# GpSimd's share of the weighted sum in every fourth key tile, and set-up loads in the order of need

## The diff under test

The tiles that GpSimd shares go from every second (tile 0 left out) to every fourth (tile 0 left out), from 15 to 7 of 32. Set-up loads get semaphores by use and another order; six loads move to ScalarE's queue. The modulation products are split around the projections of block 0, and the rows for its normalisation are released on their own.

```diff
-SHARED = [tile % 2 == 0 and tile > 0 for tile in range(TILES)]
+SHARED = [tile % 4 == 0 and tile > 0 for tile in range(TILES)]
...
 # SyncE
             sp.dma_start(xin[:, :, :], x_blocks[0]).then_inc(x_in, 16)
-            cload(wmod_s, wmod.rearrange("(k p) n -> p k n", p=P))
             for b in range(NB):
                 for k in range(2):
-                    cload(cT[:, k, b:b + 1], c[b:b + 1, k * P:(k + 1) * P].rearrange("b p -> p b"))
-            for dst, src in ((wq_s[:, :, :], Wq), (wk_s[:, :, :], Wk), (wv_s[:, :, :], Wv), (wo_s, Wo), (wg_s[:, :, :], Wg)):
-                cload(dst, src.rearrange("(k p) n -> p k n", p=P))
-            for dst, src, n in ((bo_r, bo, D), (gamma_r, gamma, D), (beta_r, beta, D), (bg_r[:, :], bg, NE)):
-                cload(dst, src.rearrange("(a n) -> a n", a=1).to_broadcast([P, n]))
+                    sp.dma_start(cT[:, k, b:b + 1], c[b:b + 1, k * P:(k + 1) * P].rearrange("b p -> p b"), allow_slow_non_contiguous=True).then_inc(c_in, 16)
+            sp.dma_start(wmod_s[:, :, 0:2 * D], by_rows(wmod)[:, :, 0:2 * D]).then_inc(mod_first_in, 16)
+            for dst, src in ((wq_s, Wq), (wk_s, Wk), (wv_s, Wv)):
+                sp.dma_start(dst[:, :, :], by_rows(src)).then_inc(proj_in, 16)
...
+            sp.dma_start(wmod_s[:, :, 2 * D:6 * D], by_rows(wmod)[:, :, 2 * D:6 * D]).then_inc(mod_rest_in, 16)
...
-            sp.wait_ge(consts_in, 16 * CONST_LOADS)
+            sp.wait_ge(expert_bias_in, 16 * 2 * NE)
...
 # TensorE
             pe.wait_ge(c_silu, 1)
-            for b in range(NB):
-                for n in range(3):
-                    at = 3 * b + n
-                    for k in range(2):
-                        last = pe.matmul(S[at // 2][:, at % 2, :], cwide[:, k, b, :], wmod_s[:, k, n * 512:(n + 1) * 512], start=(k == 0), stop=(k == 1))
-            last.then_inc(mod_ready, 1)
+            pe.wait_ge(mod_first_in, 16)
+            modulation(0, 0)
+            modulation(1, 0)
+            pe.wait_ge(mod_rest_in, 16)
+            modulation(0, 1)
+            modulation(0, 2)
             pe.wait_ge(consts_ready, 1)
-            for kind in PRE_PIECES:
+            pe.wait_ge(proj_in, 16 * 6)
+            for kind in ("h1T", "Q", "K"):
                 for part in range(2):
                     piece(kind, 0, part)
+            modulation(1, 1)
+            modulation(1, 2)
+            for part in range(2):
+                piece("V", 0, part)
             pe.wait_ge(rows_ready, 1)
...
 # ScalarE
-            act.wait_ge(consts_in, 16 * CONST_LOADS)
+            act.dma_start(wo_s, Wo.rearrange("(k p) n -> p k n", p=P)).then_inc(rest_in, 16)
+            act.dma_start(wg_s[:, :, :], Wg.rearrange("(k p) n -> p k n", p=P)).then_inc(rest_in, 16)
+            for dst, src, n in ((bo_r, bo, D), (gamma_r, gamma, D), (beta_r, beta, D), (bg_r[:, :], bg, NE)):
+                act.dma_start(dst, src.rearrange("(a n) -> a n", a=1).to_broadcast([P, n])).then_inc(rest_in, 16)
+            act.wait_ge(c_in, 16 * 2 * NB)
             nc.scalar.activation(csig, cT, ACT.Exp, scale=-1.0).then_inc(c_exp, 1)
-            act.wait_ge(rows_ready, 1)
-            for kind in PRE_PIECES:
-                take(kind, 0)
+            take("h1T", 0)
+            act.wait_ge(first_rows, 1)
+            take("Q", 0)
+            take("K", 0)
             round_part(0, HI)
             round_part(0, MID)
+            take("V", 0)
...
 # VectorE
-            dve.wait_ge(mod_ready, 1)
+            dve.wait_ge(mod_ready, 2)
+            dve.tensor_copy(sa_r[:, 0, :], S[0][:, 0, 0:D])
+            dve.tensor_scalar(c1a_r[:, 0, :], S[0][:, 0, D:2 * D], 1.0, None, ALU.add)
+            dve.wait_ge(proj_in, 16 * 6)
+            dve.tensor_scalar(bq_c[:, :], bq_c[:, :], 1.0 / D, None, ALU.mult).then_inc(first_rows, 1)
+            dve.wait_ge(mod_ready, 2 * 3 * NB)
+            dve.wait_ge(rest_in, 16 * 6)
...
 # GpSimd
-            pool.wait_ge(rows_ready, 1)
+            pool.wait_ge(first_rows, 1)
             normalise("one", xin, xin, rows_of_batch(c1a_r, 0), rows_of_batch(sa_r, 0), 0)
             take_off_high(0)
             low_parts(0)
+            pool.wait_ge(rows_ready, 1)
```

More of the change, by code:

```diff
@@ L347, in adaln_layer @@
         wo_s = E[4][:, 2560:2560 + 2 * D].rearrange("p (k n) -> p k n", k=2)
-        consts_in, bias_staged, zeros_ready, zero_filled = sem("consts_in"), sem("bias_staged"), sem("zeros_ready"), sem("zero_filled")
+        c_in, mod_first_in, mod_rest_in, proj_in = sem("c_in"), sem("mod_first_in"), sem("mod_rest_in"), sem("proj_in")
+        rest_in, expert_bias_in, first_rows = sem("rest_in"), sem("expert_bias_in"), sem("first_rows")
+        bias_staged, zeros_ready, zero_filled = sem("bias_staged"), sem("zeros_ready"), sem("zero_filled")
         x_in, x1_in = sem("x_in"), sem("x1_in")
@@ L426, in _, with by_rows @@
         def _(sp):
[L427 to L431, removed]
+            def by_rows(src):
+                return src.rearrange("(k p) n -> p k n", p=P)
             sp.dma_start(xin[:, :, :], x_blocks[0]).then_inc(x_in, 16)
-            cload(wmod_s, wmod.rearrange("(k p) n -> p k n", p=P))
             for b in range(NB):
                 for k in range(2):
-                    cload(cT[:, k, b:b + 1], c[b:b + 1, k * P:(k + 1) * P].rearrange("b p -> p b"))
-            for dst, src in ((wq_s[:, :, :], Wq), (wk_s[:, :, :], Wk), (wv_s[:, :, :], Wv), (wo_s, Wo), (wg_s[:, :, :], Wg)):
-                cload(dst, src.rearrange("(k p) n -> p k n", p=P))
-            for dst, src, n in ((bo_r, bo, D), (gamma_r, gamma, D), (beta_r, beta, D), (bg_r[:, :], bg, NE)):
-                cload(dst, src.rearrange("(a n) -> a n", a=1).to_broadcast([P, n]))
+                    sp.dma_start(cT[:, k, b:b + 1], c[b:b + 1, k * P:(k + 1) * P].rearrange("b p -> p b"), allow_slow_non_contiguous=True).then_inc(c_in, 16)
+            sp.dma_start(wmod_s[:, :, 0:2 * D], by_rows(wmod)[:, :, 0:2 * D]).then_inc(mod_first_in, 16)
+            for dst, src in ((wq_s, Wq), (wk_s, Wk), (wv_s, Wv)):
+                sp.dma_start(dst[:, :, :], by_rows(src)).then_inc(proj_in, 16)
             for dst, src in ((bq_c, bq), (bk_c, bk), (bv_c, bv)):
-                cload(dst[:, :], src.rearrange("(k p) -> p k", p=P))
+                sp.dma_start(dst[:, :], src.rearrange("(k p) -> p k", p=P), allow_slow_non_contiguous=True).then_inc(proj_in, 16)
+            sp.dma_start(wmod_s[:, :, 2 * D:6 * D], by_rows(wmod)[:, :, 2 * D:6 * D]).then_inc(mod_rest_in, 16)
             for e in range(NE):
-                cload(bias_stage[:, e, 0:NF], b1[e].rearrange("(f p) -> p f", p=P))
-                cload(bias_stage[:, e, NF:NF + D], b2[e:e + 1, :].to_broadcast([P, D]))
-            assert loads[0] == CONST_LOADS, loads
+                sp.dma_start(bias_stage[:, e, 0:NF], b1[e].rearrange("(f p) -> p f", p=P), allow_slow_non_contiguous=True).then_inc(expert_bias_in, 16)
+                sp.dma_start(bias_stage[:, e, NF:NF + D], b2[e:e + 1, :].to_broadcast([P, D])).then_inc(expert_bias_in, 16)
             def parts_out(b):
@@ L737, in add_pool_sum, with modulation @@
                 last.then_inc(r_block_done, 1)
+            def modulation(b, n):
+                at = 3 * b + n
+                for k in range(2):
+                    pe.matmul(S[at // 2][:, at % 2, :], cwide[:, k, b, :], wmod_s[:, k, n * 512:(n + 1) * 512], start=(k == 0), stop=(k == 1)).then_inc(mod_ready, 1)
             pe.wait_ge(c_silu, 1)
-            for b in range(NB):
-                for n in range(3):
-                    at = 3 * b + n
-                    for k in range(2):
-                        last = pe.matmul(S[at // 2][:, at % 2, :], cwide[:, k, b, :], wmod_s[:, k, n * 512:(n + 1) * 512], start=(k == 0), stop=(k == 1))
-            last.then_inc(mod_ready, 1)
+            pe.wait_ge(mod_first_in, 16)
[4 more added lines that the diff above has]
+            modulation(0, 2)
             pe.wait_ge(consts_ready, 1)
-            for kind in PRE_PIECES:
+            pe.wait_ge(proj_in, 16 * 6)
+            for kind in ("h1T", "Q", "K"):
                 for part in range(2):
                     piece(kind, 0, part)
+            modulation(1, 1)
+            modulation(1, 2)
+            for part in range(2):
+                piece("V", 0, part)
             pe.wait_ge(rows_ready, 1)
@@ L1011, in _ @@
                 part = [modr[b][:, n * D:(n + 1) * D] for n in range(6)]
-                dve.tensor_copy(sa_r[:, b, :], part[0])
-                dve.tensor_scalar(c1a_r[:, b, :], part[1], 1.0, None, ALU.add)
+                if b > 0:
+                    dve.tensor_copy(sa_r[:, b, :], part[0])
+                    dve.tensor_scalar(c1a_r[:, b, :], part[1], 1.0, None, ALU.add)
                 dve.tensor_copy(sb_r[:, b, :], part[3])
@@ L1027, in _ @@
                 link(dve.tensor_tensor(gshift_r[:, b, :], scr3[:, 1, :], beta_r, ALU.mult))
```

(3 more changed lines are left out.)

## The computation

```python
mod = (_silu(c) @ wmod).reshape(2, 6, 1, -1)          # sa, ca, ga, sb, cb, gb
h = _layernorm(x) * (1 + ca) + sa
Q, K, V = h @ Wq + bq, h @ Wk + bk, h @ Wv + bv       # each reshaped to (N, heads, L, dh)
scores = einsum('neax,nebx->neab', Q * scale, K * scale)
A = softmax(scores, axis=2)                            # over the queries
Out = einsum('neab,neax->neax', A, V)                  # the keys are summed, then times V
x = x + ga * (Out @ Wo + bo)
h = _layernorm(x) * (1 + cb) + sb
x = x + gb * moe(h)                                    # top 2 of 8 experts, bias, layernorm
```

## Baseline

| | |
|---|---|
| time, median of 3 | 5450.32 us (5445.09 to 5452.38) |
| profiled execution, its own time | 5439.95 us |
| span of the profiled execution | 5438.2 us |
| busy: TensorE, VectorE | 4896.2 us (90%), 5065.5 us (93%) |
| busy: ScalarE, GpSimd | 4290.9 us (79%), 3554.3 us (65%) |
| copy and minimum of a chunk, VectorE | x4096, 4795.2 us, 1216 ns each |
| weighted sum, TensorE | x16384, 1980.2 us |
| GpSimd: weigh a quarter; add it | x448, 1117 ns each; x448, 2402 ns each |
| mean granted clock of TensorE | 0.983 |

### Profiler output for the unedited kernel

The page is one execution under the profiler, slowest core; times in us unless marked ns, Lnnn a source line. Parts: engine busy times, 40 slices in busy tenths (PEclk is TensorE's granted clock), DMA queues, the critical chain, the costliest instruction groups (busy, mean ns, idle before and its releaser), DMA issues. The chain is left out here.

```text
span 5438.2 us, 91238 instructions
## 1 busy us (share of the span) xinstructions
PE 4896.2 (90%) x30925; PEld 1903.8 (35%) x31496; DVE 5065.5 (93%) x10206; ACT 4290.9 (79%) x3386; POOL 3554.3 (65%) x4831
## 2 busy tenths in 40 slices
PE   3888888999999999999999999999999999999954
PEld 1222223333333333333333333333333333344333
DVE  3999999999999999999999999999999999999921
ACT  1888888888888888888888888888888888888821
POOL 1566666656677666876677666776577766777543
PEclk7999999999999999999999999999999999999978
DMA  5442221344343334444334443333434433454236
GB/s 147 112 119 34 30 32 55 82 94 90 80 103 88 78 83 91 103 99 83 80 80 101 100 85 77 91 91 82 94 87 101 96 79 79 92 130 104 71 131 200
DMA packets 500531, 495.98 MB, mean 91 GB/s; under 512 B 38112, under 2 KB 411232, under 8 KB 500064
## 3 DMA queue, kind: packets, MB, share of 16 engines
q1 hardware_dynamic: 462784, 424.55, 35.0%
q0 software_dynamic: 12288, 33.57, 2.0%
q10 hardware_dynamic: 24992, 31.99, 1.8%
HBM read 363.09 MB, written 126.89 MB: 90 GB/s over the span
## 5 line engine op out<-in xcount | busy, mean ns | idle before, releaser
L868 DVE TENSOR_SCALAR_CACHE_REDUCE E<-S 128x1024 f32<-128x1024 f32 x4096 | 4795.2, 1216 | 120.9 <-PE S L716 110.2
L775 ACT ACTIVATE E<-E,row_min 128x4096 f32<-128x4096 f32 x1024 | 3799.8, 3711 | 834.9 <-DVE row_min L875 831.0
L716 PE MATMUL S<-qT,kT 128*128 128x512 bf16 x7621 | 2267.3, 383 | 295.0 <-DVE E L868 191.2
L727 PE MATMUL R<-E,wsum 128*32 128x512 f32 (+1 forms) x16384 | 1980.2, 555 | 57.2 <-POOL wsum L1092 55.7
L1088 POOL TENSOR_TENSOR rz<-zsum,minus_one 128x1 f32<-128x1 f32 x1024 | 565.3, 552 | 1305.6 <-ACT E L775 1288.0
L716 PEld LDWEIGHTS S<-qT,kT 128*128 128x128 bf16 x8192 | 594.4, 98 | 2111.2 <-DVE E L868 1518.0
L1108 POOL TENSOR_TENSOR pool_sum<-pool_sum,E 128x1024 f32<-128x1024 f32 x448 | 1076.1, 2402 | 37.4
L727 PEld LDWEIGHTS R<-E,wsum 128*32 128x32 f32 x16384 | 322.7, 108 | 932.9 <-issue 834.1
L1106 POOL TENSOR_SCALAR E<-E,rz 128x1024 f32<-128x1024 f32 x448 | 500.6, 1117 | 0.3
L679 PEld LDWEIGHTS M<-xT,w1s 128*128 128x128 f32 x2576 | 339.0, 193 | 57.5 <-issue 11.6
L690 PE MATMUL M<-w2s,hid 128*128 128x256 f32 x1288 | 334.2, 382 | 11.3 <-ACT hT L781 11.3
(11 more groups left out here) (205 smaller groups left out, 2646.7 us busy)
## 6 DMA issues: line engine op xcount, KB each, us to landing
w1s<-in_L_ffn_W SPq DMA_DIRECT2D x161, 512.0 KB
w2s<-in_L_ffn_W SPq DMA_DIRECT2D x161, 512.0 KB, 4.4
sorted_dram<-hid SPq DMA_DIRECT2D x12, 2816.0 KB, 24.3
qT<-q_dram SPq DMA_DIRECT2D x256, 128.0 KB, 6.4
kT<-k_dram SPq DMA_DIRECT2D x256, 128.0 KB, 7.1
E<-in_L_ffn_W SPq DMA_DIRECT2D x46, 512.0 KB, 4.5
bias_s<-bias_dram SPq DMA_DIRECT2D x161, 130.0 KB
xs<-sorted_dram SPq DMA_DIRECT2D x161, 128.0 KB
```

Source lines behind the costliest of these rows:

```text
L716: last = pe.matmul(S[n % 3][:, h, :], kT[b % 2][:, tile_cols(tile)], qT[b % 2][:, q0:q0 + 512], start=True, stop=True)
L727: last = pe.matmul(R[32 * q:32 * q + 32, h, :], wsum[T % 3][:, DH * (1 - e):DH * (3 - e)], heads[:, q, e, h, :], start=(tile == 0 and e == ...
L775: nc.scalar.activation(E[T % RING][:, :], E[T % RING][:, :], ACT.Exp, bias=row_min[T % 3][:, :], scale=-1.0, accum_out=zsum[T % 3][:, :]). ...
L868: dve.tensor_scalar(E[T % RING][:, ch * CHUNK:(ch + 1) * CHUNK].rearrange("p (h n) -> p h n", h=2), S[n % 3][:, :, :], -1.0, None, ALU.mul ...
```

## Timing with the edit

The edit saved 1.1% of the run time.

The kernel after takes 5388.68 us (median of 4 runs, 5384.7 to 5392.28), the kernel before, in the same runs, 5449.78 us. The ratio is 0.989, with a 95% interval of 0.9878 to 0.9902: 61 us less. The profiled execution took 5385.71 us, its span is 5384.0 us. Between the two spans lie 54 us; the rest is that the profiled execution of before was faster than the timed ones.

What follows compares the result with a forecast made beforehand. The prediction took VectorE to bound the key-tile loop, with other engines deciding at both ends of the span. It summed 5450 - 40 (set-up) - 5 (loop) = 5405 us, range 5372 to 5438 us.

Steps and rivals of the forecast that it cites:

- Set-up, 40 us forecast: Ahead of the key-tile loop: separate semaphores and earlier first rows bring the first score from 108.62 to near 68 us.
- Two steps inside: In set-up: first exponential near 7 us; batch-0 products at the slow duration ahead of the first transpose, near 23 us.
- about 2 us were forecast for V: In set-up: V leaves the path to the first score, saving about 2 us.
- Loop, 5 us forecast: In the loop over key tiles: about 25 us of waits gone against 20 us of new VectorE stalls, net 5 us gained.
- The opposition named in the forecast: In the loop: TensorE gets 108 us more work, GpSimd about 256 x 3.5 us less; neither sets the end alone.
- 25 us gained and 20 us lost: In the loop: lighter GpSimd removes about 25 us of waits; TensorE's added work puts 20 us of new stalls on VectorE.
- The step that failed: In the loop: lighter GpSimd helps through TensorE's 55.7 us wait for its weights and VectorE's 58.0 us for TensorE; about 25 us goes.
- The strongest rival: In the loop: odd tiles' three units no longer fit beside the scores, VectorE waits 77 us, 5487 us; slower given 0.08.
- fits on average but not everywhere: In the loop: TensorE's idle 7 us of 200 shrinks by 4.6 us; where that does not fit, 20 us of VectorE stalls.

## Review

### Why the prediction held, and where it was thin

The change made the kernel 61 us faster, 5449.8 to 5388.7 us; the forecast was 5405 us, 45 us faster, and the measured time lies in its range. The main cause is the set-up: with the new set-up alone the kernel took 5402.0 us, 45.5 us less than before, and with the new share alone 5432.4 us, 15.1 us less.

*Set-up, 40 us forecast.* The mechanism held and the size nearly: the first score came at 65.4 us instead of 108.6, where 68 was forecast. It splits along the trace into 13.2 us for the earlier start of ScalarE's first exponential (24.98 to 11.78 us), 26.1 us for the shorter way from it to GpSimd's first normalisation, and 3.9 us after that. With the early release of the first rows undone, the loads kept, the kernel took 5415.4 us, 26.7 us more: nearly the second part, measured by itself. Two steps inside were off and cancelled, which is luck. The exponential was forecast near 7 us and came at 11.78, because its loads of c landed that late, though issued by 3.2 us. And the products ahead of the first transpose were forecast at the slow duration throughout, but after four of their sixteen matmuls the spacing of weight loads fell from 0.85 to 0.43 us and stayed there through the projections, so the transpose came at 22.42 us, where 23 was forecast. In the trace of before the spacing of the products' loads had fallen as far, after six of 24 matmuls.

Q's eight matmuls took 1.96 us instead of 3.75. Before, TensorE had stood idle for 21.95 us ahead of the transpose, and the granted clock from 61 to 75 us was 0.58, between its two levels (0.5 and 1.0); after, it was busy almost up to the transpose, and from 23 to 36 us the clock was 1.00. With the early rows undone, the idle time (21.60 us) and the 3.75 us came back. From the normalisation to the store of K the way became 6.7 us shorter. Of that, 4.0 us were saved between the start of the transpose and the end of K's matmuls, and 2.7 us by V, which had stood ahead of the rounding of Q and K and now stands behind it; about 2 us were forecast for V, nothing for the rest. The reload of Q and K then took 2.7 us longer.

*Loop, 5 us forecast.* The net was 13.3 us by the medians, with the new set-up in both. From VectorE's first chunk copy to the end of its last, the two traces differ by 15.4 us of its busy time and 1.5 us of its idle time. The opposition named in the forecast is real. Four kernels that change GpSimd's work and TensorE's work separately show it: GpSimd's lighter load alone is worth 49.9 us while TensorE keeps its old load, or 38.7 us under the new one; TensorE's added work alone costs 25.4 or 36.6 us. In VectorE's waits for TensorE the forecast put 25 us gained and 20 us lost; measured were 28.9 and 19.7 us gained, 16.1 and 25.3 us lost, by which of the other engine's loads was kept. So those terms were well sized, and their net, 63.8 to 60.2 us, is as small as forecast. The rest of the gain came from something else.

*The step that failed* is the one that let GpSimd act on the loop through late weights alone. GpSimd also holds VectorE directly: a comparison with both inputs in SBUF that begins inside certain operations of GpSimd lasts until they are over. Three comparisons of VectorE, gt and eq (128 x 128) and over (128 x 64), took 44.1 us with the old share (at the new set-up) and 26.6 us with the new one: 17.5 us of VectorE's own time, of the size of the whole net. No term of the sum had it. Over is held by the addition of the shared quarter (8.7 us, now 1.8) and gt by its weighing (19.9 us, now 15.8). Eq (15.5 us, now 9.0) is held by the sum of the experts' rows, which GpSimd makes whatever the share; eq only begins at another moment now. With TensorE's added work alone it fell as far, GpSimd's work unchanged, so these 6.5 us are a matter of timing. The durations in the trace of before would have told: gt takes 278 to 293 ns in twelve of its 32 instances and over 226 ns in one of eight, where their medians are 814 and 1218 ns. The Trainium skill, in "SBUF — State Buffer", section "SBUF: two separate sides", calls the port pair that VectorE and GpSimd share an exclusive lock, held for the whole instruction, and counts a VectorE operation with two SBUF inputs against a GpSimd operation that reads SBUF among those that take it. The trace agrees: one over began at 1445.44 us inside an addition and ended at 1446.66, the addition at 1446.59; one gt began at 3662.22 us inside a weighing and ended at 3663.03, the weighing at 3662.89; while the chunk copy, which reads PSUM, kept its 1216 to 1218 ns under every share.

*The strongest rival*, a wait of 0.3 us in each of 256 tiles and 77 us in all because the three units of an odd tile no longer fit, had the right form and a third to a half of its size: TensorE's added work cost 25.4 to 36.6 us, 0.10 to 0.14 us per tile. It is uneven. Where TensorE's units alone became whole, the odd tiles 9, 13, 21 and 25 grew by 0.14 to 0.28 us and 5, 17 and 29 by at most 0.04. With the share moved from tiles 4, 8, ..., 28 to 2, 6, ..., 30, so that other odd tiles carry the whole units, the kernel took 5423.9 us, 35 us more than after; the seven odd tiles that lost their relief grew by 0.23 to 0.36 us each. The rival's 0.3 us is thus nearly right for some tiles; the change happens to put part of its whole units into tiles that take them almost for nothing (5, 17 and 29), which the forecast's "fits on average but not everywhere" left unplaced.

What stays open: of GpSimd's 49.9 or 38.7 us, VectorE's waits for TensorE make 28.9 or 19.7 and the three comparisons 16.2 or 10.0. How much of those waits comes through late weights was not separated; TensorE's own waits for weights fell from 55.9 to 22.3 us with GpSimd's lighter load alone. Why the loads of c landed only at 11.78 us was not found.

### What to carry to other kernels

Time ahead of the loop, in which every engine waited for one chain, came off the end here nearly one for one: give each load a semaphore by its use, and release the first consumer by what it reads. When work moves from an engine with room to one near the bound, price both sides, and look at which slots of the schedule the work lands in: the same share in other tiles differed by 35 us here. Read the durations of VectorE's two-input operations by shape, minimum beside median. Where they lie far apart, look in the timeline for an operation of GpSimd that was running; here that was the cause, and no wait in the profile showed it.

### What the runs showed of the hardware

A VectorE comparison of 128 x 64 elements took 220 to 226 ns alone and 1148 to 1222 ns where it began inside a GpSimd addition of 2.4 us, ending 0.08 to 0.09 us behind it; its record counts the hold as busy time. Moving the additions by two tiles brought its mean from 221 to 878 ns, and that of another comparison, 128 x 184, from 1262 to 350 ns. Comparisons of 128 x 128 elements took about 280 ns alone, up to 903 ns beside a GpSimd multiplication by a column (128 x 1024, 1.1 us) and up to 1370 ns beside a GpSimd sum (128 x 512, 1.35 us) in the kernel before. Four loads of c, 128 elements each and issued by 3.2 us, released their reader only at 11.78 us, beside large loads.
